# A sparse attention kernel: sums ahead of the last two packed parts, words ahead of a tile's end, the exponential ahead of two copies

## The diff under test

Three orders are changed, each within one engine's list. On TensorE the packing of parts 2 and 3 of the tile that is scanned moves behind the turning of the dense piece and the sums of the unit. On ScalarE `exp_chunk` moves ahead of the copy of the next tile's turned rows and of the copy of the last piece's sums. On VectorE `take_words` and the piece's maximum (`shift_piece`) move ahead of `attend`. No instruction is added or taken away.

```diff
@@ TensorE, in the loop over units
                 if k in PIECE_AT:
                     begin_piece(k)
-                if scan:
-                    pack_part(SCAN_AT[k] + 1, 2)
-                    pack_part(SCAN_AT[k] + 1, 3)
                 piece = k in PIECE_AT and PIECE_AT[k][1] is not None
                 if piece:
                     turn_piece(k)
...
                 last.then_inc(summed, 1)
+                if scan:
+                    pack_part(SCAN_AT[k] + 1, 2)
+                    pack_part(SCAN_AT[k] + 1, 3)
                 if piece:
                     sum_piece(k)
@@ ScalarE
                     mask_part(t + 1, 1)
+                begun, ended = PIECE_AT.get(k), PIECE_AT.get(k - 1)
+                exp_chunk(k)
                 if c == 0 and p + 1 < T:
                     copy_xs(p + 1)
-                begun, ended = PIECE_AT.get(k), PIECE_AT.get(k - 1)
                 if ended and ended[1] is not None:
                     copy_sums(k - 1)
-                exp_chunk(k)
@@ VectorE
-                if c == 0 and p > 1:
-                    attend(p - 1)
                 if k in SCAN_AT:
                     take_words(SCAN_AT[k])
                 if begun and begun[1] is not None:
                     shift_piece(k)
+                if c == 0 and p > 1:
+                    attend(p - 1)
                 weigh_chunk(k)
```

## The computation

```python
q, k, v = (x @ Wq + bq, x @ Wk + bk, x @ Wv + bv)        # (N, 4, 32)
attn = einsum('nhc,mhc->hnm', q, k) / sqrt(32)
neg  = where(adj == 0, -inf, attn)
e    = where(adj == 0, 0, exp(neg - max(neg)))
out  = (e / sum(e)) @ v                                    # per head, (N, 128)
x_r  = x @ Ws + bs
beta = sigmoid(concat([out, x_r, out - x_r]) @ Wb)
y    = layernorm(x + beta * x_r + (1 - beta) * out)
```

## Baseline

| | before |
|---|---|
| median of three executions | 2166.56 us |
| the profiled execution, its own time | 2163.02 us |
| its span | 2161.2 us |
| TensorE busy (matmul / weight load) | 1143.5 / 687.2 us |
| VectorE busy | 1313.1 us |
| ScalarE busy | 835.9 us |
| GpSimd busy | 1203.0 us |
| mean granted TensorE clock | 0.682 of full speed |

### Its profile

How to read it: one execution, slowest core, us unless ns; L and a number is a source line. 1 busy time by engine, 2 the same in 40 slices (tenths; PEclk the granted TensorE clock), 3 DMA queues, 4 the chain that set the end, 5 groups by cost and what they waited for, 6 DMA issues and landing times.

```text
span 2161.2 us, 19995 instructions
## 1 busy us (share of the span) xinstructions
PE 1143.5 (53%) x4708; PEld 687.2 (32%) x4708; DVE 1313.1 (61%) x3330; ACT 835.9 (39%) x1581; POOL 1203.0 (56%) x1745
## 2 busy tenths in 40 slices
PE   6315445476456754656566355763576563342444
PEld 5103222243224432334334232431343232131233
DVE  5758756587556775457656553745484656764355
ACT  2323223244534352334635443543463553330112
POOL 4535526656466646665664557447536454656362
PEclk9557666677657666567768666766686676565565
DMA  9729736566657656566767655764677575213130
GB/s 344 301 71 302 248 113 231 166 245 226 250 190 273 244 207 216 205 209 227 262 241 264 210 192 207 260 239 164 237 279 258 175 261 189 83 60 97 53 87 28
DMA packets 129220, 438.45 MB, mean 203 GB/s; under 512 B 25319, under 2 KB 60606, under 8 KB 96334
## 3 DMA queue, kind: packets, MB, share of 16 engines
q1 hardware_dynamic: 74718, 297.15, 37.5%
q0 software_dynamic: 53808, 135.83, 20.6%
q10 hardware_dynamic: 576, 4.19, 0.5%
HBM read 417.69 MB, written 19.44 MB: 202 GB/s over the span
## 4 chain that ended last, share of the span: by engine, by line
DVE 25%; issue 24%; PE 20%; another core or an unknown queue 11%; DVEq 9%; ACT 8%; ACTq 1%; DMA 1%; POOL 0%; POOLq 0%
PE s_ps_w L764 5%; PE s_acc L911 5%; ACT s_mask L935 4%; DVE s_raw L1126 4%; DVE s_kv L1124 3%; DVE s_wtop L1164 2%; PE s_ps_key L809 2%; DVEq L1163 2%; DVE s_kv L1146 2%; ACT s_diag L952 2%; PE s_ps_key L827 2%; DVE s_top L1208 2%; DVEq L1313 2%; DVE s_d_max L1324 1%
## 5 line engine op out<-in xcount | busy, mean ns | idle before, releaser
L734 POOL DMA_INDIRECT s_kv<-kv_rows,s_rec_in x1057 | 1053.3, 997 | 703.8 <-issue 336.1
L764 PE MATMUL s_ps_w<-s_mask,s_bit_w 128*128 128x512 bf16 x1008 | 371.7, 520 | 276.6 <-ACT s_mask L935 188.9
L935 ACT ACTIVATE s_mask<-s_adj_in 128x2048 bf16<-128x2048 f32 x252 | 478.2, 1900 | 96.9 <-remote 44.6
L911 PE MATMUL s_acc<-s_kv,ident 128*128 128x128 f32 x2114 | 325.6, 317 | 222.2 <-issue 146.3
L911 PEld LDWEIGHTS s_acc<-s_kv,ident 128*128 128x128 f32 x2114 | 310.8, 231 | 243.2 <-issue 152.0
L764 PEld LDWEIGHTS s_ps_w<-s_mask,s_bit_w 128*128 128x128 bf16 x1008 | 114.1, 122 | 502.5 <-ACT s_mask L935 240.6
L959 ACT COPY s_xs<-s_ps_x 128x128 f32<-128x128 f32 x63 | 16.4, 261 | 413.8 <-PE s_ps_x L786 197.7
L827 PE MATMUL s_ps_key<-s_d_v,s_d_wT 128*128 128x32 f32 x512 | 88.3, 303 | 163.9 <-issue 148.1
L715 POOL DMA_INDIRECT out_rows<-s_yout,s_rec_in x63 | 64.8, 1029 | 172.1 <-ACT s_yout L988 158.4
L1126 DVE TENSOR_REDUCE s_raw<-s_kv 128x56 f32<-128x1792 f32 (+17 forms) x76 | 152.5, 2007 | 10.6 <-issue 5.5
L1124 DVE TENSOR_TENSOR s_kv<-s_kv,s_ps_q 128x1792 f32<-128x1792 f32 (+17 forms) x76 | 152.6, 2008 | 8.1 <-DMA s_kv<-kv_rows,s_rec_in 6.2
(11 more groups left out here) (258 smaller groups left out, 1540.6 us busy)
## 6 DMA issues: line engine op xcount, KB each, us to landing
s_adj_in<-in_adj SPq DMA_DIRECT2D x248, 1024.0 KB
s_kv<-kv_rows,s_rec_in POOLq DMA_INDIRECT x1057
kv_rows<-s_kv SPq DMA_DIRECT2D x16, 512.0 KB, 7.6
s_rec_in<-node_records SPq DMA_DIRECT2D x62, 106.0 KB
s_kv<-in_x_cols SPq DMA_DIRECT2D x4, 1024.0 KB, 8.7
s_adj_in<-in_adj ACTq DMA_DIRECT2D x4, 1024.0 KB
s_d_in<-in_x_cols SPq DMA_DIRECT2D x8, 512.0 KB
s_d_v<-kv_rows SPq DMA_DIRECT2D x8, 512.0 KB
```

Source lines behind the costliest of these rows:

```text
L734: nc.gpsimd.indirect_dma_start(out=kv[0:n, START[k] + s], out_offset=None, in_=kv_dram[:, :], in_offset=bass.IndirectOffsetOnAxis(ap=rec_i ...
L764: last = nc.tensor.matmul(w[:], bit_w[:, slab], mask[:, k % 2, s * WORD:(s + 1) * WORD], start=False, stop=(slab == SLABS - 1))
L911: last = nc.tensor.matmul(acc[:, c * D:(c + 1) * D], ident[:], kv[:, START[k] + s, D:2 * D], start=(s == 0), stop=(s == SIZES[k] - 1))
L935: nc.scalar.activation(mask[:, q % 2], adj_in[:, q % ADJ_RING], ACT.Sign, accum_out=edges[:, t, h:h + 1]).then_inc(masked, 1)
```

## Measured

Slower: a run takes 3.4% more time than it did.

The changed kernel takes 2246.83 us by the median of ten executions (2229.35 to 2254.14 us), against 2167.69 us for the kernel before (2156.75 to 2179.27 us). The ratio is 1.0345, with a 95% interval of 1.0309 to 1.0381: 79 us slower. The profiled execution has a span of 2234.1 us, against 2161.2 us before.

What follows compares the result with a forecast made beforehand. No engine was taken as full: loops among TensorE, VectorE and ScalarE, and stretches with no visible cause, pace the units. From 2166.6 us, 35 us gained and 48 us charged gave about 2180 us, range 2105 to 2260 us.

Steps and rivals of the forecast that it cites:

- The packing fills no gap any more: Units with a dense head: parts 2 and 3 follow the sums in series, so the next unit's masks and scores come later.
- Attend between the maximum and the weighing, about 2 us: Units with a dense head: attend after the maximum, gate exponential ahead of the head's, about 2 us more between scores and sums.
- The charge of 1.5 us a unit, 48 us: The 32 units with a dense head: 1.5 us charged for each, 48 us slower.
- 4 to 5 us of new series: Loop of a unit with a dense head: packing in series and attend's new place together add 4 to 5 us.
- VectorE's slack: VectorE's list hides part of the cost: TensorE's sums seldom waited for the weighing (19 times, 72.6 us), other waits give slack.
- The gain of 35 us where no head is: About half of the 44 units without a dense head: 1 to 2.5 us off each, some 35 us.
- the sums were held up behind parts 2 and 3: TensorE: sums no longer stand behind eight matmuls that take 2.17 us at the higher clock, 3.41 us at the lower.
- The prediction's strongest way to a faster kernel, 2115 us: GpSimd gets slots 2 to 3.4 us earlier at most of 19 waits: about 2115 us; faster by over 1% had 0.33.

## Review

### Why the prediction was right in its range and too small in its size

The main cause. The change is 79 us slower because of the new orders of TensorE and VectorE: parts 2 and 3 are packed behind the sums, and `attend` stands between the maximum and the weighing. Both put work in series in the 32 units that carry a dense head, which take 999.3 us instead of 914.8 us, 2.64 us more each by the mean. With the packing order put back alone the changed kernel took 2201.88 us, 45 us less; with VectorE's order put back alone it took 2196.89 us, 50 us less. With the packing order alone the kernel took 2209.03 us, 39 us more than before; with VectorE's order alone 2184.23 us, about 16 us more. In the units with a head these two lose 40.5 and 43.3 us by themselves, and all three changes together 84.5 us.

How VectorE's order costs is shown: its loss is spread over the units (median 1.5 us), and the step that it lengthens is 1.7 us longer. How the packing order comes to its 40.5 us is shown only in part. Its median unit loses 0.2 us, and two neighbouring units make 12.7 us of it. Also, TensorE now stands idle before it turns a head's weights, and the turning and the sums run at a lower clock: a sum takes 352 ns instead of 317 ns and a matmul of the turning 427 ns instead of 346 ns, and in the head units both together are busy 41 us longer with the packing order alone, 33 us with all three. No run separates this from the waits.

- **The packing fills no gap any more: right.** The prediction said that parts 2 and 3 used to run on TensorE beside the maximum and the head's exponential, and now delay the next unit's masks and scores. The time from the last sum of a unit to the first packing for the next tile went from 5.23 us to 8.13 us in these units, to 8.70 us with the packing order alone, and back to 5.14 us with it undone. What the prediction left out is the clock: it put nothing for the turning and the sums being slower once TensorE stands idle before them. The masks' waits for TensorE rose from 64 us to 463 us.
- **Attend between the maximum and the weighing, about 2 us: right.** The weighing starts 1.61 us after the head's shift instead of 0.08 us before its recorded end. The head's exponential stands behind the gate's and starts 1.90 us after the shift instead of 0.05 us by the mean. Putting attend ahead of the maximum in the changed kernel gave 2206.13 us, some 41 us back; moving only the gate's exponential behind the head's gave 2226.90 us, an interval that overlaps that of the changed kernel. There the sums start 0.21 us after the weighing's end, so the weighing is the release that remains.
- **The charge of 1.5 us a unit, 48 us: too small.** It is 2.64 us a unit, 84.5 us. The prediction took 4 to 5 us of new series and let VectorE's slack hide two thirds of it, on the ground that the sums seldom waited for the weighing. This step failed: that wait was the wrong one to read for slack. The sums followed the weighing's end by 0.79 us on average in these units, so there was little to hide in, and of the 54 us that VectorE's order adds before the weighing (1.68 us in each of 32 units) 43.3 us came through.
- **The gain of 35 us where no head is: wrong.** The 19 plain units took 348.0 us against 347.3 us, and the 16 around a ranking 492.0 us against 487.4 us; only the 8 with a projection gained, 12.4 us. The step that failed is that the sums were held up behind parts 2 and 3, and that ScalarE's wait for turned rows, 375 us with the exponential behind it, delayed the weighing. In the 44 units without a head the sums began 0.75 us after the weighing's end before and 0.67 us after the change, so they weren't held up to begin with. In the plain units the exponential did start earlier after its input, 0.30 us instead of 1.96 us, but the weighing then started 3.99 us behind it instead of 2.55 us. And the wait of ScalarE for TensorE moved from the copy of the turned rows to the masks, 64 us before and 463 us after.
- **The prediction's strongest way to a faster kernel, 2115 us, in which GpSimd gets its slots earlier: did not happen.** GpSimd's wait for the sums rose from 230.8 us to 303.0 us.

So the sum was 2166.6 - 35 + 48, and the two profiled runs put -7 us (12.4 us off with a projection, 5.3 us on in the other units without a head) and +84.5 us in the places of the two terms. The measured 2246.83 us lies in the range of 2105 to 2260 us near its upper end, and slower by over 1% was the likeliest of the three outcomes with 0.40, but the central time of 2180 us was 67 us too low, since both terms erred to the same side. The width of the range held the result, not the sum.

A wait at the head of an engine's list holds all that stands behind it: of the gate exponential's waits of 105.4 us, 97.4 us stood in units with a head, ahead of the head's exponential. The Trainium skill, page "PSUM — Partial Sum Buffer", section "Engine vs sequencer instructions", says that the queues of ScalarE and VectorE are strictly first in, first out. The timeline agrees: in the unit shown the head's exponential began 2.51 us after its shift, behind the gate's two instructions and a short copy.

What stays open: the ratios of TensorE's order alone (1.0189) and VectorE's alone (1.0065) add up to 2.5% of the 3.45%. VectorE's order costs 16 us by itself and 50 us beside the other two; why is not shown. ScalarE's order beside TensorE's gave 0.8% less, and beside VectorE's 0.9% more (1.0150 with the packing put back, against 1.0065), each with intervals that touch or overlap. Whether it costs something only in that company isn't settled; ScalarE's order was not run alone.

### What to carry to other kernels

When engines wait for each other in a loop, look at each wait and ask what runs on the other engines during it: here eight matmuls and one short VectorE stage cost little because they filled the waits for the maximum, the exponential and the scores. Before work is moved behind the step that seems urgent, read how long that step really waited for it, in the kind of unit where both occur (here the sums began 0.79 us after the weighing); and before a stage is delayed, look for what stands behind its consumer in another engine's list. A wait that shrinks from 375 us to 66 us is no gain when the engine then waits elsewhere for the same producer. And work that fills TensorE's wait may also bear on the clock of what follows: look at the mean time of the matmuls behind it (317 ns against 352 ns here).

### What the runs showed of the hardware

In both kernels there are stretches in which TensorE's and VectorE's short instructions come one to three microseconds apart while GpSimd keeps its pace. The timeline of the kernel before shows one:

```profile
946.87 31.54 SPq L563 DMA_DIRECT2D s_adj_in<-in_adj  x4
...
956.58 0.21 PE L827 MATMUL s_ps_key<-s_d_v,s_d_wT 128*128 128x32 f32 x1 [2.60 <-issue]
...
958.02 0.23 DVE L1208 MAX8 s_top<-s_cand 128x8 f32<-128x72 f32 x1 [1.80 <-issue]
...
958.36 0.91 POOL L734 DMA_INDIRECT s_kv<-kv_rows,s_rec_in  x1 [0.30 <-issue]
```

A matmul of 0.21 us comes after 2.60 us with nothing to wait for. Of the four loads in the first row two were issued by 949 us and two from 976 us on. The gaps are no matter of busy DMA engines alone: they last until 970 us, though the DMA engines' busy share falls from 0.82 in 946 to 957 us to 0.10 in 957 to 970 us. The Trainium skill, page "Runtime: NRT & Kernel Launch", section "Instruction fetch mechanics", says that engines fetch their instructions by DMA in blocks and that this is mostly hidden. No run here shows whether fetching is what these gaps are; between 946 and 973 us the trace has one packet of the instruction queues, of 8 KB at 951 us.

TensorE's signals can also come late by the profile. In the 26 waits of the changed kernel's masks that end in "remote", the mask starts within 0.1 us of the packing's signal in nearly all, but 2.5 to 25.7 us after the recorded end of that packing's last matmul. (Ends of matmuls are modelled.) What held the signals isn't shown.

Such a stretch lengthens whatever unit it falls in: the longest time from one weighing to the next among the units with a head was 48.6 us before and 64.7 us after, against medians of 28.5 us in both. The two medians don't belong to the same unit; compared unit by unit the median loss is 2.3 us, near the mean of 2.64 us. But the unit of 64.7 us took 61.3 us with the packing order alone and at most 39.0 us in the runs that leave the packing where it was. Runs with the same order of TensorE's list agree there, so their agreement does not show that the 29 us of this unit come from the steps in series.
